# Early half's query stack built by SBUF-to-SBUF transfers instead of TensorE products, with new order lists

## What was changed

The 8 jobs `pr.A.p` leave TensorE's and ScalarE's lists. Instead GpSimd clears a new buffer `QsA` (job `eq`, early in its list), and the queue of SyncE, behind its last load, issues 12 transfers from `q_parts` into `QsA`, each of 64 partitions by 256 bfloat16 values into 8 partitions. So that each is one plain block, the columns of the query weights, the rotary tables and the selection table are permuted on the host. Score and maximum products of tiles 0 and 1 read `QsA` and wait for all 12 transfers; the first score product waits only for the late half's 8 pairs. All four lists are new from end to end, experts included; among other things, `idle` jobs that stood between the key jobs now stand before the first transposes, and `q2.A` (third part of the early queries) moves far back in VectorE's list.

```diff
-idle.0.2 idle.0.7 xt.B q.B xt.A r.B k q.A r.A idle.0.3 v idle.0.6 K.0 pr.B.0 pr.B.1 idle.0.2 K.1 M.0.0 M.0.1 idle.0.1 M.0.2
-pr.B.2 pr.B.3 pr.B.4 M.0.3 pr.B.5 M.0.4 pr.B.6 M.0.5 M.0.6 pr.B.7 pr.A.0 pr.A.1 M.0.7 pr.A.2 M.1.0 pr.A.3 pr.A.4 M.1.1 pr.A.5
-M.1.2 T.0 M.1.3 pr.A.6 M.1.4 pr.A.7 M.1.5 M.1.6 S.0.3.0 S.0.3.1 M.1.7 S.0.0.0 M.2.0 S.0.0.1 M.2.1 S.0.1.0 M.2.2 S.0.1.1 M.2.3
...
+idle.0.2 idle.0.7 idle.0.3 idle.0.6 idle.0.2 xt.B r.B q.B xt.A k q.A r.A v K.0 pr.B.0 pr.B.1 K.1 M.0.0 M.0.1 M.0.2 pr.B.2
+pr.B.3 M.0.3 M.0.4 pr.B.4 M.0.5 M.0.6 pr.B.5 pr.B.6 M.0.7 M.1.0 M.1.1 M.1.2 pr.B.7 T.0 M.1.3 M.1.4 S.0.3.0 S.0.3.1 M.1.5 M.1.6
...
-pw.B pw.A ones sel.0.0.0 sel.0.0.1 sel.0.1.0 root sel.0.1.1 hi.0 sel.1.0.0 hi.1 bl sel.1.0.1 sel.1.1.0 hi.2 hi.3 sel.1.1.1
...
+pw.B pad eq pw.A ones bl sel.0.0.0 sel.0.0.1 sel.0.1.0 sel.0.1.1 root hi.0 hi.1 hi.2 hi.3 hi.4 hi.5 sel.1.0.0 sel.1.0.1
...
-PAIRS = [(h, p) for h in HALVES for p in range(NKK * NG)]
+PAIRS = [("B", p) for p in range(NKK * NG)]
+EARLY_ROWS = [(half, r) for r in range(len(Q_PART)) for half in range(2)]
+def stack_row(half, r):
+    return HALF * half + HD * r + (MAX_ROWS if half == 0 and HD * r >= MAX_ROW else 0)
...
+        QsA = sb("QsA", [P, NKK * NG, S // 2], BF16)
+        def stacked(i, kk, rows=slice(0, P)):
+            at = slice(P * (i % 2), P * (i % 2) + P)
+            return Qs[rows, kk, :, at] if i >= 2 else QsA[rows, NG * kk:NG * (kk + 1), at]
...
             sp.dma_start(dn_s[:], down).then_inc(dn_in, 16)
+            sp.wait_ge(early_zero, 1)
+            for half, r in EARLY_ROWS:
+                part, row = Q_PART[r], stack_row(half, r)
+                sp.wait_ge(done[f"q{part}.A"], 1)
+                sp.dma_start(QsA[row:row + HD, :, :], q_parts[HALF * half:HALF * (half + 1), part, HALVES["A"]]).then_inc(early_in, 16)
...
+            def early_rows():
+                pool.first(g.memset(QsA[:].bitcast(F32), 0.0)).then_inc(early_zero, 1)
...
-                first_pair = PAIRS.index(("B" if i >= 2 else "A", NG * kk + heads * (b // 2)))
-                pe.wait_ge(pair_stack, max(2, first_pair + heads))
+                if i >= 2:
+                    pe.wait_ge(pair_stack, max(2, PAIRS.index(("B", NG * kk + heads * (b // 2))) + heads))
+                else:
+                    pe.wait_ge(early_in, 16 * len(EARLY_ROWS))
```

More of the change, by code:

```diff
@@ L68 @@
[L68 to L71, removed]
@@ new lines @@
+pr.B.3 M.0.3 M.0.4 pr.B.4 M.0.5 M.0.6 pr.B.5 pr.B.6 M.0.7 M.1.0 M.1.1 M.1.2 pr.B.7 T.0 M.1.3 M.1.4 S.0.3.0 S.0.3.1 M.1.5 M.1.6
+S.0.0.0 S.0.0.1 M.1.7 M.2.0 S.0.1.0 S.0.1.1 idle.0.1 M.2.1 S.0.2.0 S.0.2.1 T.1 M.2.2 M.2.3 M.2.4 gr.0 S.1.3.0 S.1.3.1 S.1.0.0
+M.2.5 M.2.6 gr.1 M.2.7 S.1.0.1 M.3.0 M.3.1 S.1.1.0 gr.2 gr.3 S.1.1.1 M.3.2 M.3.3 flip V.0.0 spread M.3.4 M.3.5 M.3.6 S.1.2.0
+T.2 V.0.1 S.1.2.1 S.2.2.0 M.3.7 M.4.0 S.2.2.1 S.2.0.0 M.4.1 S.2.0.1 M.4.2 M.4.3 S.2.1.0 S.2.1.1 V.0.2 T.3 V.0.3 T.4 M.5.0
@@ new lines @@
+S.3.2.0 M.5.1 M.5.2 S.3.2.1 S.3.0.0 S.3.0.1 M.5.3 M.6.0 S.3.1.0 M.6.1 S.3.1.1 S.4.1.0 M.7.0 S.4.1.1 T.5 V.1.0 T.6 V.1.1
+S.4.0.0 S.4.0.1 oT.0 S.5.1.0 S.5.1.1 M.7.1 onT.0 V.1.2 y.0 S.5.0.0 S.5.0.1 S.6.0.0 oT.1 S.6.0.1 T.7 V.2.0 onT.1 V.2.1 y.1 x2.0
+S.7.0.0 S.7.0.1 idle.3.2 oT.2 idle.3.7 onT.2 idle.3.3 x2.1 y.2 V.3.0 U.0.0 G.0.0 lg.0 G.1.0 oT.3 x2.2 U.1.0 G.2.0 onT.3 G.3.0
+y.3 U.2.0 U.3.0 lg.1 G.0.1 G.1.1 lg.2 U.0.1 U.1.1 idle.4.5 idle.4.2 x2.3 U.2.1 G.2.1 G.3.1 rT.0 idle.4.4 G.0.2 lg.3 U.3.1
+G.1.2 U.0.2 rT.1 U.1.2 U.2.2 G.2.2 bi.0 bi.1 G.3.2 U.3.2 U.4 G.4 G.5 U.5 rT.3 rT.2 D.0 bi.2 bi.3 U.6 U.7 G.6 G.7 D.1 D.2 D.3
@@ L76 @@
+G.8 U.8 G.9 U.9 G.10 U.10 U.11 D.4 D.5 D.6 D.7 G.11 G.12 U.12 G.13 U.13 D.8 D.9 D.10 G.14 U.14 D.11 U.15 G.15 D.12 D.13 D.14
+D.15
 """.split()
 SCALAR_ORDER = """
-xc.B xc.A k0 q0.B k1 q1.B vv Kl.0 q0.A pr.B.0 pr.B.1 Kl.1 pr.B.2 pr.B.3 q1.A pr.B.4 pr.B.5 pr.B.6 pr.B.7 pr.A.0 pr.A.1 pr.A.2
-pr.A.3 pr.A.4 pr.A.5 mT.0 pr.A.6 pr.A.7 E.0.3.0 E.0.3.1 E.0.0.0 E.0.0.1 E.0.1.0 mT.1 E.0.1.1 E.0.2.0 E.0.2.1 E.1.3.0 E.1.3.1
-E.1.0.0 E.1.0.1 E.1.1.0 E.1.1.1 mT.2 E.1.2.0 E.1.2.1 E.2.2.0 E.2.2.1 E.2.0.0 mT.3 E.2.0.1 E.2.1.0 mT.4 E.2.1.1 E.3.2.0 E.3.2.1
@@ L82 @@
[L82 to L85, removed]
@@ L86 @@
-RG.8 GL.7 GL.8 RG.9 RU.9 GL.9 RG.10 RU.10 RU.11 GL.10 RG.11 GL.11 RG.12 GL.12 RU.12 RU.13 RG.13 RU.14 GL.13 RG.14 GL.14 RU.15
-RG.15 GL.15
+xc.B xc.A q0.B k0 k1 vv q1.B Kl.0 q0.A pr.B.0 pr.B.1 Kl.1 q1.A pr.B.2 pr.B.3 pr.B.4 pr.B.5 pr.B.6 pr.B.7 mT.0 E.0.3.0 E.0.3.1
+E.0.0.0 E.0.0.1 E.0.1.0 E.0.1.1 E.0.2.0 mT.1 E.0.2.1 E.1.3.0 E.1.3.1 E.1.0.0 E.1.0.1 E.1.1.0 E.1.1.1 E.1.2.0 mT.2 E.1.2.1
+E.2.2.0 E.2.2.1 E.2.0.0 E.2.0.1 E.2.1.0 E.2.1.1 mT.3 mT.4 E.3.2.0 oc.0 E.3.2.1 E.3.0.0 E.3.0.1 E.3.1.0 E.3.1.1 E.4.1.0 mT.5
@@ new lines @@
+mT.6 E.4.1.1 E.4.0.0 E.4.0.1 E.5.1.0 E.5.1.1 onT.0 oc.1 E.5.0.0 E.5.0.1 E.6.0.0 E.6.0.1 onT.1 mT.7 oc.2 x2.0 E.7.0.0 E.7.0.1
+onT.2 x2.1 oc.3 RU.0.0 RG.0.0 RG.1.0 lexp.0 x2.2 RU.1.0 onT.3 RG.2.0 RG.3.0 RU.2.0 RU.3.0 RG.0.1 RG.1.1 RU.0.1 RU.1.1 lexp.1
+x2.3 RG.2.1 RU.2.1 RG.3.1 RG.0.2 RU.3.1 RU.0.2 RG.1.2 rT.0 rT.1 RU.1.2 RU.2.2 lexp.2 lexp.3 RG.2.2 RG.3.2 GL.0 RU.3.2 GL.1
+GL.2 rT.2 rT.3 RU.4 RU.5 RG.4 RG.5 GL.3 GL.4 GL.5 RG.6 RG.7 RU.6 RU.7 RG.8 GL.6 RU.8 RU.9 RG.9 GL.7 GL.8 GL.9 RU.10 RU.11
+RG.10 RG.11 RG.12 GL.10 GL.11 RG.13 RU.12 RU.13 GL.12 GL.13 RG.14 RU.14 GL.14 RU.15 RG.15 GL.15
@@ L88 @@
 """.split()
 VECTOR_ORDER = """
[L91 to L94, removed]
@@ L95 @@
-x2n.2 lg.0 x1.3 lo.5 x2n.3 lg.1 cs.0 x2l.3 cs.1 rt.0 lg.2 lg.3 rt.1 cs.2 cs.3 rt.2 bi.0 rt.3 bi.1 AC.0 bi.2 AC.1 bi.3 AC.2 AD.0
-AC.3 AD.1 AD.2 AC.4 AD.3 lo.6 AC.5 AD.4 AC.6 AD.5 AC.7 lo.7 AC.8 AD.6 AD.7 AC.9 AC.10 AD.8 AD.9 AC.11 AD.10 AC.12 AD.11 AC.13
-AD.12 AC.14 AD.13 AC.15 AD.14 AD.15
+st.B av.B xn.B st.A av.A xn.A qc.B qs.B qa.B kc ka qs.A kl ql.B k2 qc.A q2.B qa.A Kh.0 ql.A Kh.1 M.0.0 M.0.1 M.0.2 M.0.3 M.0.4
+M.0.5 M.0.6 M.0.7 M.1.0 cut.0 M.1.1 M.1.2 M.1.3 M.1.4 M.1.5 M.1.6 M.1.7 cut.1 M.2.0 M.2.1 M.2.2 q2.A M.2.3 M.2.4 M.2.5 M.2.6
@@ new lines @@
+M.2.7 M.3.0 M.3.1 wm wtop M.3.2 M.3.3 wsq cut.2 wsc M.3.4 M.3.5 M.3.6 M.3.7 M.4.0 cut.3 M.4.1 M.4.2 M.4.3 cut.4 lo.0 lo.1
+M.5.0 M.5.1 M.5.2 M.5.3 M.6.0 cut.5 M.6.1 M.7.0 cut.6 lo.2 lo.3 lo.4 on.0 M.7.1 cut.7 x1.0 lo.5 on.1 x2n.0 lo.6 x1.1 on.2
+x2n.1 lo.7 x1.2 x2n.2 lg.0 on.3 cs.0 rt.0 x1.3 lg.1 x2n.3 lg.2 cs.1 cs.2 x2l.3 rt.1 lg.3 cs.3 bi.0 rt.2 rt.3 bi.1 AC.0 AC.1
+bi.2 bi.3 AC.2 AC.3 AC.4 AC.5 AD.0 AD.1 AD.2 AD.3 AC.6 AC.7 AC.8 AD.4 AD.5 AD.6 AD.7 AC.9 AC.10 AC.11 AD.8 AD.9 AC.12 AD.10
+AD.11 AC.13 AC.14 AD.12 AC.15 AD.13 AD.14 AD.15
@@ L104 @@
+sel.1.1.0 sel.1.1.1 sel.2.0.0 hi.6 hi.7 sel.2.0.1 sel.2.1.0 sel.2.1.1 rs.0 sel.3.0.0 sel.3.0.1 rs.1 sel.3.1.0 sel.3.1.1 x2l.0
+x2l.1 rs.2 x2l.2 rs.3 MN.0 MN.1 MN.2 MN.3 MN.4 MN.5 MN.6 MN.7 MN.8 MN.9 MN.10 MN.11 MN.12 MN.13 MN.14 MN.15
 """.split()
@@ L253, in build @@
         q_parts, k_parts = sb("q_parts", [P, 3, S], BF16), sb("k_parts", [P, 3, P], BF16)
-        Qs, Ks = sb("Qs", [P, NKK, NG, S], BF16), sb("Ks", [P, 2, NKK, S], BF16)
+        Qs, Ks = sb("Qs", [P, NKK, NG, S // 2], BF16), sb("Ks", [P, 2, NKK, S], BF16)
+        QsA = sb("QsA", [P, NKK * NG, S // 2], BF16)
         Vs = sb("Vs", [P, NT, NKV, OW])
+        def stacked(i, kk, rows=slice(0, P)):
+            at = slice(P * (i % 2), P * (i % 2) + P)
+            return Qs[rows, kk, :, at] if i >= 2 else QsA[rows, NG * kk:NG * (kk + 1), at]
         negmax, mcast = sb("negmax", [P, 2 * NT, 2, NG]), sb("mcast", [P, 2 * NT, 2, 2, NG], BF16)
@@ L301, in build @@
         st_done, mv_done = sem("st_done"), sem("mv_done")
-        pair_rep, pair_stack = sem("pair_rep"), sem("pair_stack")
+        pair_rep, pair_stack, early_zero, early_in = sem("pair_rep"), sem("pair_stack"), sem("early_zero"), sem("early_in")
         x_fill, x_read = ([sem(f"{n}{s}") for s in (0, 1)] for n in ("x_fill", "x_read"))
@@ L426, in clip @@
                 pool.first(g.tensor_scalar(low[:, e % RING], low[:, e % RING], 2 * LIMIT, None, ALU.min)).then_inc(clip_done, 1)
-            stages = {"pw": first_deviation, "ones": upper_ones, "bl": bias_limits, "root": weights_root, "hi": high_weights, "pad": pad_logits, "sel": select, "rs": deviation, "x2l": low_inputs, "MN": clip}
+            stages = {"pw": first_deviation, "ones": upper_ones, "bl": bias_limits, "eq": early_rows, "root": weights_root, "hi": high_weights, "pad": pad_logits, "sel": select, "rs": deviation, "x2l": low_inputs, "MN": clip}
             for job in POOL_ORDER:
@@ L527, in maximum @@
                 for k in range(heads):
-                    last = pe.first(mm(bank[:, k, :], Qs[:, kk, heads * (b // 2) + k, cols(i)], Ks[:, half, kk, 0:w],
+                    last = pe.first(mm(bank[:, k, :], stacked(i, kk)[:, heads * (b // 2) + k, :], Ks[:, half, kk, 0:w],
                               start=False, stop=True, skip_group_check=True))
@@ L553, in scores @@
                     pe.wait_ge(pair_stack, len(PAIRS))
```

(24 more changed lines are left out.)

7 lines of the change are left out of this document (removed).

## The computation

```python
x = x + attention(layernorm(x))      # causal, 16 heads of 8, 4 key-value heads, rotary positions
    q, k = rope(x @ wq), rope(x @ wk)
    scores = einsum('bshd,bthd->bhst', q, k) * scale      # masked, softmax, @ v, @ wo
x = x + moe(layernorm(x))            # 16 experts, top 4 of the router
    gate, up = x @ gate_up_proj + bias ; act = (clip(up) + 1) * gate * sigmoid(alpha * gate)
    out = sum over experts of scores * (act @ down_proj + bias)
```

## Where the time went without the edit

| what | value |
|---|---|
| device time, median of 3 (lowest to highest) | 111.48 us (111.41 to 111.5) |
| span of the profiled execution, slowest core | 109.9 us (cores: 109.1 to 109.9) |
| busy over the span: PE, DVE, ACT, POOL | 92%, 81%, 73%, 56% |
| granted TensorE clock, core 0 | 1.000 (cores: 0.991 to 1.000) |
| 16 to 19 us, of 3.00: PE, DVE, ACT busy | 3.00, 2.97, 1.77 us |
| 19 to 22 us, of 3.00: PE, DVE, ACT busy | 3.00, 3.00, 2.08 us |
| 35 to 40 us, of 5.00: PE, DVE, ACT busy | 5.00, 3.52, 3.14 us |
| 45 to 50 us, of 5.00: PE, DVE, ACT busy | 5.00, 2.83, 4.78 us |
| chain that ended last, by engine | PE 82%, DVE 5%, DMA 4%, ACT 3% |

### One profiled run, no edit

The page is one execution under the profiler, slowest core; times in us unless marked ns, Lnnn a source line. Parts: engine busy times, 40 slices in busy tenths (PEclk is TensorE's granted clock), DMA queues, the critical chain, the costliest instruction groups (busy, mean ns, idle before and its releaser), DMA issues.

```text
span 109.9 us, 2296 instructions; the slowest of 8 cores (109.1 to 109.9 us)
## 1 busy us (share of the span) xinstructions
PE 100.7 (92%) x782; PEld 64.2 (58%) x782; DVE 88.9 (81%) x264; ACT 80.5 (73%) x165; POOL 61.6 (56%) x72
## 2 busy tenths in 40 slices
PE   4959989999999999999999998999999999999840
PEld 1425857864773556544444866746776685766730
DVE  0367999999968695938869877888999879999880
ACT  4011577678973789999992899998998998998700
POOL 6942000004020496998476923599499999978600
PEclk9999999999999999999999999999999999999999
DMA  1789998700000000000000000000000000000003
GB/s 48 82 255 322 368 286 267 303 21 3 6 0 0 0 0 6 0 3 0 0 0 0 6 0 0 3 0 6 0 0 0 0 0 6 3 0 3 0 0 96
DMA packets 2748, 5.74 MB, mean 52 GB/s; under 512 B 672, under 2 KB 2096, under 8 KB 2480
## 3 DMA queue, kind: packets, MB, share of 16 engines
q1 hardware_dynamic: 2736, 5.60, 17.4%
HBM read 5.33 MB, written 0.26 MB: 51 GB/s over the span
## 4 chain that ended last, share of the span: by engine, by line
PE 82%; DVE 5%; DMA 4%; ACT 3%; issue 2%; POOL 0%; SPq 0%; DVEq 0%; ACTq 0%
PE ps_s L636 19%; PE ps_o L568 9%; PE ps_s L554 8%; PE ps_m L689 7%; PE ps_m L528 5%; PE ps_s L507 4%; DMA X<-x 4%; PE ps_x L689 4%; PE ps_s L528 3%; PE ps_m L526 2%; PE ps_o L689 2%; PE ps_o L644 2%; PE ps_x L540 2%; PE ps_x L621 2%; PE ps_s L526 1%
## 5 line engine op out<-in xcount | busy, mean ns | idle before, releaser
L426 POOL TENSOR_SCALAR low<-low 128x512 f32<-128x512 f32 x16 | 26.9, 1679 | 7.0 <-ACT low L800 6.1
L756 ACT ACTIVATE probs<-ps_s 128x512 f32<-128x512 f32 x40 | 21.6, 601 | 1.6 <-PE ps_s L554 1.2
L411 POOL TENSOR_SCALAR_AFFINE_SELECT probs<-probs 128x512 f32<-128x512 f32 x16 | 10.4, 662 | 21.4 <-ACT probs L756 21.3
L636 PE MATMUL ps_s<-x2hl,gu_hi 128*128 128x512 f16 (+2 forms) x96 | 20.9, 308 | 0.5 <-ACT low L800 0.3
L939 DVE TENSOR_REDUCE negmax<-ps_m 128x1 f32<-128x512 f32 (+3 forms) x30 | 18.0, 634 | 2.9 <-PE ps_m L528 2.8
L791 ACT ACTIVATE glu<-ps_s,gate_b,w_neg 128x512 f32<-128x512 f32 (+2 forms) x24 | 15.1, 635 | 1.1 <-PE ps_s L636 1.0
L800 ACT ACTIVATE low<-ps_s,up_b,w_neg 128x512 f32<-128x512 f32 (+2 forms) x24 | 14.8, 636 | 0.7 <-PE ps_s L636 0.5
L636 PE MATMUL ps_s<-x2hl,gu_lo 128*128 128x512 f16 (+2 forms) x48 | 14.5, 308 | 0.0
L401 POOL TENSOR_SCALAR gu_hi<-gu_s,w_scale 128x512 f16<-128x512 f32 x8 | 12.9, 1620 | 1.8 <-DVE w_scale L924 1.6
L554 PE MATMUL ps_s<-Qs,Ks 128*128 128x512 bf16 x40 | 13.6, 380 | 0.0
L1019 DVE SCALAR_TENSOR_TENSOR acts<-low,glu 128x512 f32<-128x512 f32 x16 | 11.7, 733 | 1.5 <-POOL low L426 0.9
(11 more groups left out here) (174 smaller groups left out, 188.6 us busy)
## 6 DMA issues: line engine op xcount, KB each, us to landing
gu_s<-gate_up SPq DMA_DIRECT2D x1, 2048.0 KB, 15.3
dn_s<-down SPq DMA_DIRECT2D x1, 1024.0 KB, 15.6
selq_s<-sel_q SPq DMA_DIRECT2D x1, 768.0 KB, 8.6
con<-consts SPq DMA_DIRECT2D x1, 384.5 KB, 6.0
X<-x SPq DMA_DIRECT2D x2, 128.0 KB, 3.4
con_a<-consts_a SPq DMA_DIRECT2D x1, 256.0 KB, 6.8
out<-y_out SPq DMA_DIRECT2D x4, 64.0 KB, 1.6
selk_s<-sel_k SPq DMA_DIRECT2D x1, 192.0 KB, 6.7
```

What stands on the lines that cost most here:

```text
L426: pool.first(g.tensor_scalar(low[:, e % RING], low[:, e % RING], 2 * LIMIT, None, ALU.min)).then_inc(clip_done, 1)
L636: last = pe.first(mm(bank[:, at], w[:, e, which, :], x2hl[:, xp, at], start=(k == 0), stop=(k == 2)))
L756: act.first(a.activation(probs[:, slot(t, j), kk, half, :], ps_s[:, s % SCORE_BANKS, :], ACT.Exp)).then_inc(exp_done, 1)
```

## A guess before measuring

It took TensorE and VectorE as full from 16 to 25 us, VectorE's reductions setting the first cut. Terms of -1.1, -0.4, +0.4 and -0.5 us sum to -1.6 us: 109.9 us, range 108.6 to 111.2.

## Timing with the edit

New time over old: 1.0294, so slower.

The changed kernel takes 114.62 us (median of 4, 114.53 to 114.72) where the kernel before takes 111.44 us beside it (111.12 to 111.5): ratio 1.0294, 95% interval 1.0277 to 1.031. It is slower by 3.2 us.

The account below looks back on a forecast made before the run.

Parts of the forecast that it names:

- The transfers are off the path: One GpSimd clearing and 12 transfers, not read before tile 1's maxima some ten microseconds later, were put off the path.
- The first exponential no longer waits for the early pairs, -1.1 us: ScalarE's first exponential, at 25.27 us, would no longer wait for the last early pair, copied until 24.79 us: -1.1 us.
- The third part of the early queries moves behind the first cut, -0.4 us: The 0.41 us step of the early queries moves behind the first cut of the maxima: -0.4 us on the path.
- 20 fillers ahead of the first transposes instead of 9 cost 0.4 us: On TensorE, fillers at 0.13 us each end near 7.86 us, where the first transposes started at 7.46 us: +0.4 us.
- the sentence on the slower end: Fillers delay the start, their old gaps lie open, the clock falls, expert order opens waits: about 112.3 us; slower 0.17.
- TensorE's relief gives 0.5 us more: TensorE, full later too, could count more of its 3.3 us of removed stacking products, limited by ScalarE: -0.5 us.
- the sum carries to the end: The -1.6 us should reach the kernel's end, since projection and experts start when the last exponentials allow.
- The price of the new order in the expert half: Cost of the rewritten expert order, said to be unreadable from these rows; no size given, it widens the range.

## Review

### Why the prediction was wrong

The forecast was 109.9 us, range 108.6 to 111.2 us; the kernel took 114.62 us, outside the range and on the other side.

**The main cause of the measured outcome is the rewritten order lists, not the transfers.** With the transfers alone, on the lists of before, the kernel took 111.30 us, ratio 0.9979 (0.9968 to 0.9989). With the new lists it took 114.62 us, and with the new lists but the filler products (products that nobody reads) in their old places 113.34 us. So the transfers are worth -0.16 us, the places of the fillers 1.28 us, and the rest of the new lists 2.04 us. By the spans of the slowest core, the first exponential starts 0.5 us later than before (25.78 against 25.27 us), the stretch from there to the first expert activation is 2.07 us longer (51.68 against 49.61 us, and the same to 0.03 us on all eight cores), and the end is 0.6 us longer (35.6 against 35.0 us).

- The transfers are off the path: right. They are issued between 15.5 and 29.6 us, the first of them before the third part of the early queries is there, and first read at 37.4 us (core 0); no instruction waited for them, and the run with the transfers alone shows that they cost nothing.
- The first exponential no longer waits for the early pairs, -1.1 us: it holds only together with the new lists. From the start of the copy of the maxima's rows to the first exponential it took 2.17 us on every core before and takes 1.14 to 1.15 us with the new lists, which is -1.0 us. With the transfers alone it takes 2.06 us, -0.1 us: in the old list four products of the maxima stand between the product that places the rows and the first score product (the new list has two), and TensorE began the score product at 24.38 us on core 0, only 0.47 us earlier than before. So the early pairs were not the only thing that the first exponential waited for. The rows themselves came 0.3 us earlier with the transfers alone (13.64 to 13.69 us behind the second pair of transposes, against 13.94 to 14.08 us).
- The third part of the early queries moves behind the first cut, -0.4 us: right. From VectorE's first reduction to its first cut it took 5.76 to 5.78 us before and with the transfers alone; it takes 5.39 to 5.40 us with the new lists on every core that keeps its clock.
- 20 fillers ahead of the first transposes instead of 9 cost 0.4 us: the mechanism was right, the term too small. In the median of the cores the transposes start at 8.21 us instead of 7.38 us, +0.83 us, and on the core that ended last +1.12 us (8.61 against 7.49 us). The fillers were also missing where they had stood: TensorE was busy 1.99 us of the 3 us from 13 to 16 us on that core, and from 16 to 19 us it was granted 0.65 of its clock; on three more cores 0.50 to 0.56. This danger stood only in the sentence on the slower end (about 112.3 us, chance 0.17), outside the sum. With the fillers back in their places, and nothing else, the kernel took 113.34 us: the term is 1.28 us, not 0.4.
- TensorE's relief gives 0.5 us more, and the sum carries to the end: this failed. The products taken from TensorE all stood ahead of 24.4 us, and there VectorE's reductions were full as well: the 5.77 us from its first reduction to its first cut did not shrink with the transfers alone. Behind that TensorE does pace the attention, but nothing was taken from it there: from 24 to 58 us it had work in 33.9 of the 34 us on every core before, and in 33.6 to 33.9 us with the transfers alone. And the gain did not carry: of 0.48 us at the first exponential on core 0, 0.24 us was left at the rows of the second group of maxima (27.62 against 27.86 us), which VectorE's reductions set, and as much at the rows behind it.
- The price of the new order in the expert half can't be read from rows of the kernel before, so it only widens the range: this is the step that decided the case. A term that couldn't be priced was entered as zero, with 1.3 us of room, and the new order cost 2.0 us (113.34 us with the fillers back against 111.30 us with the old lists; only the lists differ). It was also placed in the expert half alone. About 0.8 us belong there: with the fillers and the old order of the experts back, cores with a nearly full clock took 111.0 and 111.2 us of span instead of the 111.8 us with the fillers alone back. The rest, about 1.2 us, belongs to the attention's lists and the weight jobs (the scaling of the experts' weights on GpSimd, and VectorE's residuals of it) together, which the forecast did not name as a cost.

Where the 1.2 us lie can be read from the traces: the kernel with the fillers and the old order of the experts back, on a core with a nearly full clock, against the transfers alone. The second pair of transposes starts at 9.8 us, with the transfers alone at 9.18 us on the latest core, +0.6 us: the new VectorE list takes the second half's statistics behind the first half's normalising (at 6.67 us), the old one ahead of it. From there to the copy of the first rows it is 0.1 us shorter. From that copy to the first activation it is 0.7 us longer (52.61 against 51.91 us). In that part TensorE, which waited for nothing between 24 and 58 us before, stands 1.06 us for VectorE's cut of a late group of maxima. VectorE is full without a wait from 38 to 51 us, as five of the eight residuals of the weights (3.9 us) now stand between the maxima; before, it had waited 1.3 to 1.95 us for TensorE three times.

It would be easy to stop at those weight jobs, but the runs forbid it. Put back to their old places, with the fillers as changed, the kernel took 119.51 us; with the expert order put back as well, and the fillers, 114.44 us. Moved alone in the old lists, they cost 3.7 us (114.97 us). In the old attention order the early residuals stand in front of the last cuts; in the new one the late scaling on GpSimd (1.99 us) stands in front of a norm. These mixtures are slower than either whole set of lists with its fillers among the key jobs (111.30 us old, 113.34 us new). Reordering VectorE alone, cuts ahead of the residuals, only moved the wait: the rows of the last group but one came 0.36 us earlier, those of the last 0.8 us later.

How the 1.28 us of the fillers divides is seen by core, in one execution. From the second pair of transposes to the copy of the first rows, the four cores that kept their clock took 13.17 to 13.23 us and the four whose clock fell 14.20 to 14.33 us; with the fillers back it took 13.51 us on all. So the fall of the clock cost 1.0 us, and the missing fillers gave back 0.3 us. On the core that ended last the second pair of transposes started 0.63 us later (10.43 against 9.80 us); 0.63 + 0.69 (14.20 - 13.51) is its whole 1.32 us at the first exponential. The run with only the weight jobs put back, its fillers as changed, shows the same two levels (13.16 to 13.22 us, 14.15 to 14.35 us).

Left open: no run put back the order of VectorE's statistics alone, or took away TensorE's 1.06 us wait without making another, so these two places are read and not tested.

### What to carry to other kernels

Price a rewritten order as a change of its own: when a diff swaps a mechanism and the whole schedule, the schedule can lose twenty times what the mechanism gains (3.3 us against 0.16 us), and an unpriced term belongs in the sum as a cost with a sign, not only in the width. Pick two events that every version has and compare the stretches between them on all cores: here the stretch from the first exponential to the first activation was the same to 0.03 us on eight cores, which separated the start from the rest at once. A start time itself is compared only from an event ahead of it: the median first exponential of the run with the transfers alone came 0.95 us earlier, and 0.53 us of that was an earlier second pair of transposes, which the transfers do not touch. And an engine that is full gives back nothing unless the work taken from it stood where it sets the pace. Before a filler is moved, look at what the engine does where it stood, and at the core that ends last, not at the best one.
